# Skipping ScalarE's relus for empty fifth blocks, and twelve gather buffers in the last part, in a two-FFN mixture-of-experts layer

**Trace summary.** One profiled execution on the slowest core, in us unless ns is written; L12 is line 12 of the kernel. 1 busy time (PEld: TensorE's weight loads), 2 busy tenths in 40 slices (PEclk: granted clock), 3 DMA queues, 4 the chain that ended last, 5 costly groups with the idle time before them and its releaser, 6 DMA issues. The chain is left out here.

```text
span 2132.6 us, 30288 instructions; the slowest of 8 cores (2088.9 to 2132.6 us)
## 1 busy us (share of the span) xinstructions
PE 1664.0 (78%) x10316; PEld 836.5 (39%) x10316; DVE 684.9 (32%) x1311; ACT 766.5 (36%) x1587; POOL 447.3 (21%) x421
## 2 busy tenths in 40 slices
PE   1889988788887944789999985758888987988760
PEld 0434434344433412455555542324444443444320
DVE  4372121121111243445443334452212221222455
ACT  2511322222222212477676674413333332333110
POOL 1000211111111131255543340011111110110333
PEclk9999999899899976989999986979899998999885
DMA  9996999999999977399888899975898788668668
GB/s 242 226 117 83 181 197 203 194 203 195 193 207 188 206 191 159 106 149 142 134 115 88 91 185 129 164 162 174 224 207 254 221 179 242 209 201 219 209 192 280
DMA packets 129561, 387.05 MB, mean 181 GB/s; under 512 B 10965, under 2 KB 11221, under 8 KB 125544
## 3 DMA queue, kind: packets, MB, share of 16 engines
q0 software_dynamic: 95664, 225.28, 65.1%
q1 hardware_dynamic: 31528, 150.75, 20.0%
q10 hardware_dynamic: 2192, 8.65, 1.3%
HBM read 431.50 MB, written 142.22 MB: 269 GB/s over the span
## 5 line engine op out<-in xcount | busy, mean ns | idle before, releaser
L498 PE MATMUL bk<-m,m 128*128 128x512 bf16 x1856 | 442.8, 393 | 16.1 <-DVE m L923 12.9
L484 PE MATMUL bk<-m,m 128*128 128x512 bf16 (+2 forms) x2048 | 436.6, 377 | 20.4 <-issue 10.2
L923 DVE COPY m<-bk 128x512 f32<-128x512 f32 x270 | 181.2, 689 | 469.1 <-PE bk L498 309.0
L683 ACT ACTIVATE m<-bk,m 128x512 bf16<-128x512 f32 (+1 forms) x360 | 199.1, 586 | 336.0 <-PE bk L484 304.6
L988 POOL DMA_INDIRECT m<-zd,m x135 | 129.9, 962 | 870.3 <-PE bk L613 617.7
L484 PEld LDWEIGHTS bk<-m,m 128*128 128x128 bf16 x2048 | 201.6, 102 | 245.8 <-issue 59.6
L692 ACT COPY m<-bk 128x1024 bf16<-128x1024 bf16 x135 | 135.1, 1013 | 382.6 <-PE bk L613 382.6
L498 PEld LDWEIGHTS bk<-m,m 128*128 128x128 bf16 x1856 | 181.6, 101 | 228.9 <-issue 51.6
L932 DVE TENSOR_TENSOR m<-bk,m 128x512 f32<-128x512 f32 (+1 forms) x66 | 42.2, 685 | 426.7 <-PE bk L629 426.7
L1303 PE MATMUL bk<-m,m 128*128 128x256 bf16 (+1 forms) x1088 | 135.1, 281 | 30.8 <-ACT m L1439 15.5
L1568 POOL TENSOR_TENSOR m<-m,m 128x768 bf16<-128x768 bf16 x64 | 110.7, 1729 | 201.7 <-DVE m L1545 201.7
(11 more groups left out here) (161 smaller groups left out, 1606.4 us busy)
## 6 DMA issues: line engine op xcount, KB each, us to landing
m<-eW POOLq DMA_DIRECT2D x36, 2048.0 KB, 39.4
Yd<-m SPq DMA_DIRECT2D x135, 512.0 KB, 8.0
m<-wb SPq DMA_DIRECT2D x28, 2048.0 KB, 15.0
wb<-eW POOLq DMA_DIRECT2D x64, 512.0 KB, 9.9
wb<-eW POOLq DMA_DIRECT2D x8, 2048.0 KB, 102.5
m<-x ACTq DMA_DIRECT2D x4, 2048.0 KB, 23.1
zd<-m SPq DMA_DIRECT2D x32, 256.0 KB, 12.8
out<-m SPq DMA_DIRECT2D x16, 512.0 KB, 5.8
```

The costliest lines, as they stand in the source:

```text
L484: mm = pe.matmul(bank[2 + n % 2][:, 0:w], wt[:, c, dh * P:(dh + 1) * P], XT[:, c, 0:w] if subs[i][2] == 4 else XT5[:, c, :], start=(c == 0 ...
L498: mm = pe.matmul(ybank[q % 3], H[:, c, b * P:b * P + P], wt[:, c, 512 * n:512 * n + 512], start=(c == 0), stop=(c == DC - 1))
L683: s.activation(H[:, dh, 0:w], bank[2 + n % 2][:, 0:w], AF.Relu, bias=eb1c[:, dh, subs[i][0]:subs[i][0] + 1]).then_inc(*hr.up((ps, n)))
L923: v.tensor_copy(Ys[yb % 2][:, 512 * n:512 * n + 512], ybank[q % 3]).then_inc(*yev.up((ps, q)))
```

**Old kernel.**

| | before |
|---|---|
| time, median of 3 (lowest to highest), us | 2149.52 (2135.95 to 2191.38) |
| profiled execution, time / span, us | 2135.23 / 2132.6 |
| spans of the 8 cores, us | 2088.9 to 2132.6 |
| TensorE busy (matmul) | 1664.0 us, 78% |
| ScalarE busy | 766.5 us, 36% |
| VectorE busy | 684.9 us, 32% |
| GpSimd busy | 447.3 us, 21% |
| mean DMA rate | 181 GB/s |
| gathers and other software queue, share of 16 engines | 65.1% |

**Computes.**

```
def ffn(x):                       # 15 experts, top 3, D = H = 1024
    shared = relu(x @ sW1 + sb1) @ sW2 + sb2
    probs  = softmax(x @ router_W + router_b)
    top_p, top_i = top_k(probs, 3)
    cw     = scatter(top_p at top_i)            # n x 15
    h      = relu(einsum('nd,edh->neh', x, eW1) + eb1)
    ye     = einsum('neh,ehd->ned', h, eW2) + eb2
    return shared + einsum('ned,ne->nd', ye, cw)

x = x + 0.5 * ffn(layernorm(x))
x = x + window_attention(layernorm(x))          # 16 heads, +-32 tokens
x = x + 0.5 * ffn(layernorm(x))
```

**Change tried.** On TensorE, a skipped mm1 of the fifth block raises the semaphore by eight with one small matmul (before: eight small matmuls), and a skipped mm2 by two with one (before: two). The waits for the last relu and for W2, which stood ahead of the branch of mm2, now stand inside mm2, so the skipping branch does not have them. ScalarE reads the row count too; with at most 512 rows it waits once for TensorE's signal and raises its own semaphore by eight with a nop, in place of eight relus of 128 columns. In the last part eight more gather buffers are laid over two of the four weight slots, and the gathers run up to twelve ahead.

```
--- before.py
+++ after.py
@@ -54,6 +54,12 @@
         self.n += by
         self.book[key] = self.n
         return self.h, by
+
+    def up_all(self, keys):
+
+        for k in keys:
+            self.up(k)
+        return self.h, len(keys)
 
     def again(self, by=1):
 
@@ -240,7 +246,7 @@
         yev = sig("mm2_out")
         gx = [sig(f"rows_gathered{i}") for i in range(5)]
         yst = [sig(f"y_stored{i}") for i in range(2)]
-        gy = [sig(f"y_gathered{i}") for i in range(6)]
+        gy = [sig(f"y_gathered{i}") for i in range(12)]
         cmb = sig("combined")
         outs = sig("out_stored")
         fbw = sig("general_w_loaded")
@@ -489,6 +495,9 @@
             def mm2(pe, i, blocks, again=False):
 
                 wt = wslot((ps, subs[i][0], 2))
+                if 0 in blocks:
+                    pe.wait_ge(*hr.at((ps, hseq[("m1", i, 7)])))
+                    pe_need_w(pe, (ps, subs[i][0], 2))
                 for b in blocks:
                     for n in range(2):
                         q = yseq[("m2", i, b, n)]
@@ -570,8 +579,7 @@
                         else:
                             pe.wait_ge(*tev.at((ps, tseq[("gt", i, 0)])))
                             with pe.If_lt(cnt, 4 * P + 1):
-                                for dh in range(8):
-                                    skipped(pe).then_inc(*m1d.up((ps, i, dh)))
+                                skipped(pe).then_inc(*m1d.up_all([(ps, i, dh) for dh in range(8)]))
                             with pe.Else():
                                 mm1(pe, i, 1, True)
                     elif k == "s2":
@@ -590,15 +598,11 @@
                         mm.then_inc(*m2d.up((ps, "s", g, b, n)))
                     elif k == "m2":
                         _, i, b = it
-                        if b == 0:
-                            pe.wait_ge(*hr.at((ps, hseq[("m1", i, 7)])))
-                            pe_need_w(pe, (ps, subs[i][0], 2))
                         if not split or (subs[i][2] == 4 and b < 3):
                             mm2(pe, i, [b])
                         else:
                             with pe.If_lt(cnt, (3 * P if subs[i][2] == 4 else 4 * P) + 1):
-                                for n in range(2):
-                                    skipped(pe).then_inc(*m2d.up((ps, i, b, n)))
+                                skipped(pe).then_inc(*m2d.up_all([(ps, i, b, n) for n in range(2)]))
                             with pe.Else():
                                 mm2(pe, i, [b], True)
                     elif k == "gt":
@@ -630,7 +634,18 @@
                                       biasT[0:16, 512 * h2:512 * h2 + 512],
                                       start=True, stop=True).then_inc(*m2d.up((ps, "bi", j, h2)))
 
+            def relu1(s, i, again=False):
+
+                w = P * subs[i][2]
+                for dh in range(8):
+                    n = hseq[("m1", i, dh)]
+                    s.wait_ge(*m1d.at((ps, i, dh)))
+                    s.activation(H[:, dh, 0:w], bank[2 + n % 2][:, 0:w], AF.Relu,
+                                 bias=eb1c[:, dh, subs[i][0]:subs[i][0] + 1]
+                                 ).then_inc(*(hr.again() if again else hr.up((ps, n))))
+
             def act_prog(s):
+                cnt = s.alloc_register(f"rows_of_expert_act_{ps}")
                 if load_x:
                     for g in range(4):
                         s.dma_start(R[:, 4 * g:4 * g + 4, :],
@@ -676,12 +691,16 @@
                                      bias=sb1c[:, dh:dh + 1]).then_inc(*hr.up((ps, n)))
                     elif k == "m1":
                         i = it[1]
-                        w = P * subs[i][2]
-                        for dh in range(8):
-                            n = hseq[("m1", i, dh)]
-                            s.wait_ge(*m1d.at((ps, i, dh)))
-                            s.activation(H[:, dh, 0:w], bank[2 + n % 2][:, 0:w], AF.Relu,
-                                         bias=eb1c[:, dh, subs[i][0]:subs[i][0] + 1]).then_inc(*hr.up((ps, n)))
+                        if split and subs[i][2] == 4:
+                            s.reg_load(cnt, nint[0:1, subs[i][0]:subs[i][0] + 1])
+                        if subs[i][2] == 4:
+                            relu1(s, i)
+                        else:
+                            with s.If_lt(cnt, 4 * P + 1):
+                                s.wait_ge(*m1d.at((ps, i, 7)))
+                                s.nop().then_inc(*hr.up_all([(ps, hseq[("m1", i, dh)]) for dh in range(8)]))
+                            with s.Else():
+                                relu1(s, i, True)
                     elif k == "gt":
                         _, i, b = it
                         n = tseq[it]
@@ -1586,6 +1605,10 @@
             fm = Mem(nc, XB0)
             fm.k = 3000
             Yg = [fm.take([P, D], F32) for _ in range(4)]
+            fm.off = RG + 2 * 16384
+            Yg += [fm.take([P, D], F32) for _ in range(8)]
+            assert fm.off <= ZT0
+            NG = len(Yg)
             sh = ("t", "s")
             seq = []
             cj = list(range(16))
@@ -1660,8 +1683,8 @@
                         j = it[1]
                         for q in range(TOPK):
                             n = gq.index((j, q))
-                            v.wait_ge(*gy[n % 4].at(("t", n)))
-                            v.scalar_tensor_tensor(out=R[:, j, :], in0=Yg[n % 4], scalar=w3[:, q, j:j + 1],
+                            v.wait_ge(*gy[n % NG].at(("t", n)))
+                            v.scalar_tensor_tensor(out=R[:, j, :], in0=Yg[n % NG], scalar=w3[:, q, j:j + 1],
                                                    in1=R[:, j, :], op0=ALU.mult, op1=ALU.add)
                             v.drain()
                             v.nop().then_inc(*cmb.up(("t", n)))
@@ -1679,15 +1702,15 @@
                                 v.nop().then_inc(*yev.up(("t", q)))
 
             def pool_prog(g):
-                for n in range(4):
+                for n in range(NG):
                     j, q = gq[n]
-                    g.indirect_dma_start(Yg[n % 4], None, Yd3, bass.IndirectOffsetOnAxis(
-                        ap=Sc[:, q, j:j + 1], axis=0)).then_inc(*gy[n % 4].up(("t", n), 16))
-                for n in range(4, len(gq)):
+                    g.indirect_dma_start(Yg[n % NG], None, Yd3, bass.IndirectOffsetOnAxis(
+                        ap=Sc[:, q, j:j + 1], axis=0)).then_inc(*gy[n % NG].up(("t", n), 16))
+                for n in range(NG, len(gq)):
                     j, q = gq[n]
-                    g.wait_ge(*cmb.at(("t", n - 4)))
-                    g.indirect_dma_start(Yg[n % 4], None, Yd3, bass.IndirectOffsetOnAxis(
-                        ap=Sc[:, q, j:j + 1], axis=0)).then_inc(*gy[n % 4].up(("t", n), 16))
+                    g.wait_ge(*cmb.at(("t", n - NG)))
+                    g.indirect_dma_start(Yg[n % NG], None, Yd3, bass.IndirectOffsetOnAxis(
+                        ap=Sc[:, q, j:j + 1], axis=0)).then_inc(*gy[n % NG].up(("t", n), 16))
 
             def sp_prog(sy):
                 for j in done:
```

**Effect.** Faster: a run takes 2.8% less time than it did.

| | before | after |
|---|---|---|
| time, median (lowest to highest), us | 2142.73 (2132.7 to 2191.38) | 2079.93 (2073.34 to 2152.39) |
| ratio after / before, 95% interval | | 0.9715 (0.9659 to 0.9772) |
| span of the profiled execution, slowest core, us | 2132.6 | 2079.1 |
| mean span of the eight cores, us | 2111.7 | 2058.2 |

The kernel is 2.85% faster. Where the 53.5 us of the mean span went is read from marks in the timeline of each core. The expert loop runs from the first bias matmul of the second FFN to TensorE's last instruction in it; the last part runs from GpSimd's first gather of expert results to the end.

What follows compares the result with a forecast made beforehand. TensorE was taken to set the pace in the expert loop, row gathers in the last part. Savings of 33 + 8 + 14 = 55 us from 2142.4 us gave about 2088 us, range 2060 to 2115.

Steps and rivals of the forecast that it cites:

- The wait for the relus: Expert loop: twelve waits for empty relus go, 2.8 us plus 0.3 us of small matmuls each; 37 us, 33 kept.
- What gap stays: Expert loop, at an expert without a fifth block: about 1.8 us of TensorE's 4.5 us gap stays.
- The clock: Expert loop: matmuls after the gap lose 1.5 us to a lower clock; perhaps half of 18 us returns, 8 us.
- Give-back: Expert loop: some waits pass to the transfers, already at a high share, so 33 of 37 us are kept.
- The sum of the loop: Expert loop: 33 us from the waits and 8 us from the clock, 41 us together.
- ScalarE's branch: Expert loop: ScalarE's new count load and branch should hide in its idle time.
- The last part: Last part: twelve buffers raise 241 GB/s to an estimated 275, 139.6 us to 122; 17 us less, 14 taken.
- The other side: Loop and last part: ScalarE's branches cost about the relus, last part keeps 139.6 us; about 2140 us; within 2%: 0.20.

**Why the prediction was right, and which of its terms were off.**

The prediction took 55 us off 2142.4 us, to 2088 us (exactly 2087); the measured time is 2079.93 us, ratio 0.9715 (0.9659 to 0.9772), and inside the range of 2060 to 2115. Both mechanisms that it named were seen, but both stages were mis-sized, and that the total fits is in part luck (see the last paragraph). The main cause of the outcome is two separate removals, in two stages that follow each other. In the expert loop TensorE no longer waits for relus of an empty fifth block: the loop went from 526.8 to 492.6 us (mean of the cores), and to 492.8 us with the branches alone. In the last part twelve gather buffers keep the transfers at 303 GB/s instead of 241 on the slowest core: it went from 141.6 to 111.7 us, and to 112.9 us with the buffers alone.

**The wait for the relus.** The prediction read 12 waits of 2.8 us and 0.3 us of small matmuls each, 37 us, and kept 33 since some waits would pass to others. The gap from the first small matmul, which stands for the skipped block, to the next real mm1 (the first expert matmul) fell from 69.0 to 38.5 us a core (12.2 gaps), by 30.5 us. TensorE's wait for relus at the small matmuls went whole, 34.7 us a core. It was partly replaced, though not by transfers as predicted (waits for a DMA made 0.6 us a core in the loop after): TensorE's "issue" time, in which the profile shows nothing that it waits for, rose from 22.8 to 35.7 us a core.

**What gap stays.** The prediction put 1.8 us for each. That held for neither kind of place. Where the next expert has at most 384 rows, the gap fell from 4.84 to 0.96 us; where it has more, from 6.11 only to 4.46 us. The two kinds take different branches at mm1, and most of what stays is "issue" (27 of 34 us of idle time in the gaps a core, 7.0 us at one place on core 7). The Trainium skill, "Runtime: NRT & Kernel Launch", section "Instruction fetch mechanics", says that a taken branch out of the instructions at hand makes the engine wait until they have been fetched. The rows fit that in the main: most of these waits stand behind a branch, and they lengthened when the wait that used to cover them went. But on every core at least one (3.0 to 5.8 us) stands inside a run of transposes, some instructions behind the last branch. No run here moved the code, so the cause stays open.

**The clock.** The prediction expected 8 us from a clock that no longer falls to half. mm1 behind the gaps took 178.4 us a core before and 168.5 after, 9.9 us less. The split was other than half and half: the 384-column cases came back nearly whole (12.51 to 10.71 us each, where 10.57 is the full clock), the 512-column ones hardly (15.81 to 15.60, where 13.97 is full), since behind the long gaps that stayed mm1 still started at the half clock.

**Give-back.** 30.5 and 9.9 us make 40.4, the loop lost 34.2; 6 us came back elsewhere in it, where 4 had been set aside for the transfers. They were not the transfers: outside the gaps TensorE's idle time in the loop rose from 14.7 to 19.4 us a core, 2.7 us of it mm1 waiting for relus that free its PSUM bank (0.9 to 3.6) and 2.4 us "issue" waits inside transposes (1.4 to 3.9). The sum of the loop, 41 us predicted, was 7 us too high.

**ScalarE's branch.** The prediction let it hide, and no net cost was seen. It also earns something: with TensorE's change alone and all relus kept, the loop took 497.8 us, 5 us more than with both (one profile, against 491.4 to 494.3 in five), because where the gap would be short the next mm1 then waits 2.06 us for ScalarE to free its PSUM bank.

**The last part, the term that was mis-sized.** The prediction said "at 275 GB/s (estimate) would take 122 us, 17 us less; I take 14"; the last part lost 29.9 us. The step that failed is the choice of 275 GB/s: it lies a little over the 256 GB/s that four buffers reached in the stretch without matmuls, and no row stood behind it. The transfers reached 303 GB/s, and 33.6 MB at that rate are the measured 111 us. With the shared FFN left out, four buffers gave 274 GB/s and 121.1 us, twelve gave 315 GB/s and 107.9 us. So of the 28.6 us by which twelve buffers were faster than four, 13 came from more gathers in flight alone, and 15 only where the FFN is there as well, whose results VectorE adds while the gathers go on; that is the mechanism that the prediction named. With the FFN, eight buffers gave 117.8 us.

**The other side.** The case in which the branches cost as much as the relus and the last part keeps 139.6 us did not come up: with ScalarE's branches the loop was shorter than without them, and with twelve buffers the last part took 108 to 113 us in every run.

The two misses, 7 us too much in the loop and 16 us too little in the last part, cancel in part and leave 9 us; the unchanged start of the kernel, which was 10 us longer in this profile, hides those. A total that fits is weaker evidence than the stages.

**What to carry to other kernels.**

Where a branch has made work empty, a wait for another engine's share of it is best taken out at the engine that waits; here that gave 29 of 34 us, and letting the other engine branch too gave the last 5. Before sizing such a gain, look at what stands right behind the wait: a cost that the wait had covered becomes visible, and the clock came back here mostly where the whole gap got short. For a stretch fed by gathers, do not take the rate at the present depth as its limit; ask how long the consumer stops and how many buffers that is, and leave room for the rate itself to rise with the depth.

**What the runs showed of the hardware that was not expected.**

- With nothing but gathers, adds and stores on the core, the transfers moved 274 GB/s on core 7 with up to four 512 KB gathers in flight and 315 GB/s with up to twelve, although eight cores pulled at the same time. A gather took 7.1 us to land with four and 21.1 us with twelve (medians), so three times the buffers gave 15% more rate.
- After a gap of 0.41 us mm1 ran its 64 matmuls of 384 columns in 10.56 us; after the same wait of 2.06 us for the relus it took 10.56 us at one place and 12.24 us at another. In the eight traces together, 32 of the 57 mm1 that stood 2.0 to 2.6 us behind the first small matmul ran at the full clock throughout, so a gap of that length may or may not cost the clock.
